# Selector products as 64-row pairs, the ninth tensor-product chunk in fp32, and new loop orders in a graph layer

**Trace summary.** The page is one execution under the profiler, slowest core; times in us unless marked ns, Lnnn a source line. Parts: engine busy times, 40 slices in busy tenths (PEclk is TensorE's granted clock), DMA queues, the critical chain, the costliest instruction groups (busy, mean ns, idle before and its releaser), DMA issues.

```text
span 2792.5 us, 46675 instructions
## 1 busy us (share of the span) xinstructions
PE 2376.8 (85%) x12225; PEld 1711.0 (61%) x12225; DVE 2494.8 (89%) x3345; ACT 1483.3 (53%) x2840; POOL 1921.2 (69%) x1744
## 2 busy tenths in 40 slices
PE   3111589999999999999999999999999999999833
PEld 2000256667677767777677767777677777777511
DVE  7676468999999999999999999999999999999835
ACT  2101255556566656666666656666566666666411
POOL 2552277777777777777777777777777777777230
PEclk8555689999999999999999999999999999999955
DMA  8975222444445444444444444445444445544431
GB/s 242 261 205 139 69 73 82 121 144 147 144 147 147 147 142 150 146 146 146 148 144 144 150 145 146 147 148 148 139 146 146 148 148 148 148 146 144 123 120 47
DMA packets 228907, 399.40 MB, mean 143 GB/s; under 512 B 62578, under 2 KB 93222, under 8 KB 228105
## 3 DMA queue, kind: packets, MB, share of 16 engines
q1 hardware_dynamic: 165910, 277.42, 31.7%
q0 software_dynamic: 53904, 110.47, 16.2%
q10 hardware_dynamic: 8794, 8.14, 0.9%
HBM read 312.90 MB, written 82.94 MB: 142 GB/s over the span
## 4 chain that ended last, share of the span: by engine, by line
PE 46%; DVE 17%; issue 9%; DMA 2%; POOL 2%; DVEq 1%; ACT 0%; SPq 0%; POOLq 0%
PE bank L1180 9%; PE bank L1182 8%; PE bank L1181 8%; DVE xa_t L1677 4%; PE bank L1208 4%; PE bank L1197 4%; DVE x_r L1752 2%; DVE z_l L1685 2%; PE bank L1187 2%; PE bank L1186 2%; PE bank L1262 2%; DVE val L1710 2%; PE bank L1230 2%; PE bank L1175 2%; PE bank L1157 1%
## 5 line engine op out<-in xcount | busy, mean ns | idle before, releaser
L790 POOL DMA_INDIRECT gathered<-xtab_d,src_g x784 | 867.2, 1106 | 295.5 <-issue 207.2
L790 POOL DMA_INDIRECT gathered<-qtab_d,dst_g x784 | 862.3, 1100 | 253.8 <-issue 242.1
L1180 PE MATMUL bank<-z_h,wt_h 128*128 128x512 f32 x1568 | 728.5, 465 | 14.0 <-DVE val L1710 13.9
L932 ACT ACTIVATE z_h<-xa_t 128x512 fp32r<-128x512 f32 x980 | 605.0, 632 | 183.3 <-DVE xa_t L1677 168.7
L1677 DVE TENSOR_TENSOR xa_t<-bank,r_r 128x512 f32<-128x512 f32 x980 | 653.5, 684 | 14.0 <-PE bank L1208 8.0
L1182 PE MATMUL bank<-z_h,wt_l 128*128 128x512 f32 x1568 | 620.8, 396 | 1.0 <-issue 1.0
L1181 PE MATMUL bank<-z_l,wt_h 128*128 128x512 f32 x1568 | 615.5, 393 | 0.0
L1685 DVE TENSOR_TENSOR z_l<-xa_t,z_h 128x1024 fp32r<-128x1024 f32 x392 | 474.3, 1210 | 32.9 <-ACT z_h L932 32.7
L1180 PEld LDWEIGHTS bank<-z_h,wt_h 128*128 128x128 f32 x1568 | 300.6, 192 | 116.3 <-issue 41.9
L1208 PE MATMUL bank<-s,sel 128*128 128x512 bf16 x980 | 349.3, 389 | 9.9 <-issue 7.4
L1182 PEld LDWEIGHTS bank<-z_h,wt_l 128*128 128x128 f32 x1568 | 294.8, 188 | 70.6 <-issue 1.9
(11 more groups left out here) (249 smaller groups left out, 4082.8 us busy)
## 6 DMA issues: line engine op xcount, KB each, us to landing
nrow_d<-x_r SPq DMA_DIRECT2D x196, 288.0 KB
ea<-in_ea_t SPq DMA_DIRECT2D x392, 128.0 KB, 2.9
exb<-exd_d SPq DMA_DIRECT2D x196, 256.0 KB
dmb<-exd_d SPq DMA_DIRECT2D x196, 256.0 KB
ea_c<-in_ea_t SPq DMA_DIRECT2D x56, 448.0 KB
gathered<-xtab_d,src_g POOLq DMA_INDIRECT x784
gathered<-qtab_d,dst_g POOLq DMA_INDIRECT x784
keep_c<-keep_d SPq DMA_DIRECT2D x56, 112.0 KB
```

The lines of the kernel that those rows point to most:

```text
L790: rows_in = pool.indirect_dma_start(rows[:, c % 4, k, :], None, table, bass.IndirectOffsetOnAxis(ap=picked[:, s, at:at + 1], axis=0))
L932: act.activation(z_h[:, c % 2, i, :], z[:, i, :], ACT.Copy).then_inc(zh_ok, 1)
L1180: pe.matmul(ps[:, :], wt_h[rows, w, :], high, start=start, stop=False)
```

**Timings so far.**

- median of 3 runs: 2789.64 us
- the profiled execution, span: 2792.5 us
- busy over the span: PE 2376.8 (85%), PEld 1711.0 (61%), DVE 2494.8 (89%), ACT 1483.3 (53%), POOL 1921.2 (69%)
- busy in 1500 to 1600 us: PE 99.26, PEld 73.10, DVE 98.60, ACT 62.11, POOL 77.70
- granted TensorE clock, 700 to 2600 us: 1.00
- chain that ended last, by engine: PE 46%; DVE 17%; issue 9%; DMA 2%; POOL 2%
- L942 ACT `kq_h` (scores_high), 196 times: mean 632 ns
- L1752 DVE scan (sum_values), 196 times: mean 1214 ns

**Task.**

```python
def tensor_product(x_e, sh, w, C):          # x_e [E,64], sh [E,9], w [E,128], C [64,9,128]
    acc = sh[:, 0:1] * (x_e @ C[:, 0, :])
    for s in range(1, S):
        acc = acc + sh[:, s:s + 1] * (x_e @ C[:, s, :])
    return acc * w
...
wk = mlp2(edge_features, k_w1, k_b1, k_w2, k_b2)
wv = mlp2(edge_features, v_w1, v_b1, v_w2, v_b2)
k = tensor_product(x_dst, edge_sh, wk, Cqk).reshape(-1, H, DQK)
v = tensor_product(x_dst, edge_sh, wv, Cv).reshape(-1, H, DV)
attn = jnp.einsum('ehd,ehd->eh', q[edge_src], k)
... # softmax over the edges of a node, weighted sum of v, W_out, W_self, batch norm
```

**Patch.**

- The four products of the first eight harmonics become two pairs: each pair is two matmuls on 64 rows (partitions 0 to 63 and 64 to 127, for which the harmonics are loaded twice), into the two halves of one two-bank tile. VectorE multiplies a pair in one instruction of 1024 columns. The tile is single: each spread waits for the `outer` of the one before (it waited for the one before that).
- The ninth chunk is no longer split in a high and a low part. Its half-sized coefficient matrices for keys and values lie on the two halves of the rows of one tile, and two fp32 matmuls (`ninth`) multiply them, placed behind `weights` of the next group. Its `outer_high`, its `outer_low` and its four matmuls go.
- The order of the calls in the loops of TensorE, ScalarE and VectorE is rewritten.

```diff
@@ -293,8 +297,12 @@
         both_max, d_two, rden = (in_tail(P, NT, H) for _ in range(3))
         w_two = hid[:, 0:2 * NT * H].rearrange("p (i t h) -> p i t h", i=2, t=NT)
 
-        bank = [ctx.enter_context(nc.psum_tensor(f"bank{i}", [P, G], F32)) for i in range(8)]
-        ps_xw, ps_hw, ps_s0, ps_s1, ps_k, ps_v, ps_qr, ps_att = bank
+        def bank_of(name):
+            return ctx.enter_context(nc.psum_tensor(name, [P, G], F32))
+        ps_xw, ps_hw = bank_of("ps_xw"), bank_of("ps_hw")
+        ps_s = ctx.enter_context(nc.psum_tensor("ps_s", [P, 2, G], F32))
+        ps_k, ps_v, ps_qr, ps_att = bank_of("ps_k"), bank_of("ps_v"), bank_of("ps_qr"), bank_of("ps_att")
+        bank = [ps_xw, ps_hw, ps_s[:, 0, :], ps_s[:, 1, :], ps_k, ps_v, ps_qr, ps_att]
 
 
         bad_step = sem("bad_step")
...
@@ -444,11 +452,12 @@
         CONSTS = [(iota_row, a["iota_row"]), (ident, a["ident"]), (upper, a["upper"]), (lower, a["lower"]),
                   (node_i, a["node_id"])]
         ALL_CONSTS = 16 * len(CONSTS)
-        WEIGHTS = [(sel_f, a["sel"]), (headones, a["headones"]),
+        sel_by_chunk = a["sel"].rearrange("k (j m) -> k j m", m=P)
+        WEIGHTS = [(sel_f[0:SP3, :, :], sel_by_chunk[:, bass.ds(0, NS, 2), :]),
+                   (sel_f[D:D + SP3, 0:2, :], sel_by_chunk[:, bass.ds(1, 2, 2), :]), (headones, a["headones"]),
                    (wt[:, CK:CK + 4, :], a["c_k"][0:8 * D, :].rearrange("(j p) o -> p j o", p=P)),
                    (wt[:, CV:CV + 4, :], a["c_v"][0:8 * D, :].rearrange("(j p) o -> p j o", p=P)),
-                   (wt[0:D, CK + 4, :], a["c_k"][8 * D:9 * D, :]), (wt[D:P, CK + 4, :], a["c_k"][8 * D:9 * D, :]),
-                   (wt[0:D, CV + 4, :], a["c_v"][8 * D:9 * D, :]), (wt[D:P, CV + 4, :], a["c_v"][8 * D:9 * D, :]),
+                   (w9kv[0:D, :], a["c_k"][8 * D:9 * D, :]), (w9kv[D:P, :], a["c_v"][8 * D:9 * D, :]),
                    (wt[0:D, W1KV, 0:D], a["k_w1"]), (wt[0:D, W1KV, D:P], a["v_w1"]),
                    (wt[D:P, W1KV, 0:D], a["k_w1"]), (wt[D:P, W1KV, D:P], a["v_w1"]),
                    (w2kv[0:D, :], a["k_w2"]), (w2kv[D:P, :], a["v_w2"]),
...
@@ -619,13 +628,15 @@
                 for half in range(2):
                     sp.dma_start(ea2[half * D:(half + 1) * D, c % 2, :], edges_t[:, bass.ds(group(j, c) * G, G)]
                                  ).then_inc(ea_in[c % 2], 16)
-                past(sp, shb_ps, j, c, 4, NJ)
+                past(sp, shb_ps, j, c, 4, NS)
                 hold()
                 if not isinstance(j, int) or c >= 2:
-                    landed(sp, s3_in, j, c - 2)
+                    landed(sp, s3_in, j, c - 2, 32)
                 hold()
-                sp.dma_start(s3[0:SP3, c % 4, :], sh3_d.rearrange("a s e -> (a s) e")[:, bass.ds(group(j, c) * G, G)]
-                             ).then_inc(s3_in[c % 2], 16)
+                for half in range(2):
+                    sp.dma_start(s3[half * D:half * D + SP3, c % 4, :],
+                                 sh3_d.rearrange("a s e -> (a s) e")[:, bass.ds(group(j, c) * G, G)]
+                                 ).then_inc(s3_in[c % 2], 16)
 
             def store_exponents(j, s):
                 done_batch(sp, bexp_ok, j, s, 2)
...
@@ -917,7 +929,7 @@
 
             def front_x(j, c):
                 done(act, xt_ps, j, c)
-                past(act, z_ok, j, c, 2, NJ)
+                past(act, z_ok, j, c, 2, NS)
                 act.activation(xt[:, c % 2, :], ps_xw[:, :], ACT.Copy).then_inc(xt_ok, 1)
 
             def front_h(j, c):
...
@@ -928,7 +940,7 @@
             def outer_high(j, c, i):
                 if i == 0:
                     past(act, acc_ps, j, c, 2)
-                done(act, z_ok, j, c, NJ, i + 1 - NJ)
+                done(act, z_ok, j, c, NS, i // 2 + 1 - NS)
                 act.activation(z_h[:, c % 2, i, :], z[:, i, :], ACT.Copy).then_inc(zh_ok, 1)
 
             def front_q(j, c):
...
@@ -978,6 +990,8 @@
                                b_turn[:, c // BG % 2, bass.ds(c % BG, 2, BG), :, :], ACT.Copy).then_inc(row_ok, 1)
 
             def body(j, c):
+                if live(j, c + 2):
+                    front_x(j, c + 2)
                 if live(j, c - 1):
                     scores_high(j, c - 1)
                 if live(j, c + 1):
...
@@ -985,28 +999,23 @@
                 s = batch_at(c, 8)
                 if live_batch(j, s):
                     batch_scores(j, s)
+                if live(j, c + 1):
+                    front_q(j, c + 1)
                 s = batch_at(c, 9)
                 if live_batch(j, s):
                     batch_exponents(j, s)
+                if live(j, c + 2):
+                    edge_high(j, c + 2)
                 if live(j, c + 1):
                     outer_high(j, c + 1, 0)
-                if live(j, c + 2):
-                    front_x(j, c + 2)
-                if live(j, c + 1):
-                    front_q(j, c + 1)
+                    weights_v(j, c + 1)
                     outer_high(j, c + 1, 1)
-                if live(j, c + 1):
-                    weights_v(j, c + 1)
                     outer_high(j, c + 1, 2)
                 s = batch_at(c, 10)
                 if live_batch(j, s):
                     batch_turned(j, s)
                 if live(j, c + 1):
                     outer_high(j, c + 1, 3)
-                if live(j, c + 2):
-                    edge_high(j, c + 2)
-                if live(j, c + 1):
-                    outer_high(j, c + 1, 4)
                 if live(j, c - LAG):
                     rows(j, c - LAG)
             steps(act, body)
...
@@ -1202,23 +1206,30 @@
             def spread(j, c, i):
 
                 if i == 0:
-                    landed(pe, s3_in, j, c)
-                if not isinstance(j, int) or c * NJ + i >= 2:
-                    done(pe, z_ok, j, c, NJ, i - 1 - NJ)
-                pe.matmul(bank[2 + (NJ * c + i) % 2][:, :], sel[:, i, :], s3[:, c % 4, :], start=True, stop=True
-                          ).then_inc(shb_ps, 1)
+                    landed(pe, s3_in, j, c, 32)
+                if not isinstance(j, int) or c * NS + i >= 1:
+                    done(pe, z_ok, j, c, NS, i - NS)
+                if i < 2:
+                    pe.matmul(ps_s[:, 0, :], sel[0:D, i, :], s3[0:D, c % 4, :], start=True, stop=True)
+                    pe.matmul(ps_s[:, 1, :], sel[D:P, i, :], s3[D:P, c % 4, :], start=True, stop=True
+                              ).then_inc(shb_ps, 1)
+                else:
+                    pe.matmul(ps_s[:, 0, :], sel[:, i, :], s3[:, c % 4, :], start=True, stop=True).then_inc(shb_ps, 1)
+
+            def ninth(j, c):
+                done(pe, z_ok, j, c, NS)
+                pe.matmul(ps_k[:, :], w9kv[0:D, :], z[0:D, NINTH, :], start=False, stop=False)
+                pe.matmul(ps_v[:, :], w9kv[D:P, :], z[D:P, NINTH, :], start=False, stop=False).then_inc(ninth_ps, 1)
 
             def products(j, c, i):
                 done(pe, zl_ok, j, c, NLOW, i // 2 + 1 - NLOW)
                 if i == 0:
                     past(pe, kq_ok, j, c, 1)
                     past(pe, val_ok, j, c, 1)
-                if i < 4:
-                    split_matmul(ps_k, CK + i, z_h[:, c % 2, i, :], z_l[:, c % 2, i, :], i == 0)
-                    split_matmul(ps_v, CV + i, z_h[:, c % 2, i, :], z_l[:, c % 2, i, :], i == 0)
-                else:
-                    split_matmul_last(ps_k, CK + i, z_h[:, c % 2, i, :])
-                    split_matmul_last(ps_v, CV + i, z_h[:, c % 2, i, :]).then_inc(acc_ps, 1)
+                split_matmul(ps_k, CK + i, z_h[:, c % 2, i, :], z_l[:, c % 2, i, :], i == 0, i == NF - 1)
+                mm = split_matmul(ps_v, CV + i, z_h[:, c % 2, i, :], z_l[:, c % 2, i, :], i == 0, i == NF - 1)
+                if i == NF - 1:
+                    mm.then_inc(acc_ps, 1)
 
             def scores(j, c):
                 done(pe, kql_ok, j, c)
...
@@ -1264,9 +1275,6 @@
                 tr.then_inc(row_ps, 1)
 
             def body(j, c):
-                if live(j, c + 1):
-                    spread(j, c + 1, 0)
-                    spread(j, c + 1, 1)
                 if live(j, c + 2):
                     x_turn(j, c + 2)
                 if live(j, c - 2):
...
@@ -1274,18 +1282,27 @@
                 if live(j, c + 1):
                     hidden(j, c + 1)
                     q_turn(j, c + 1)
-                for i in range(NJ):
-                    if live(j, c):
-                        products(j, c, i)
-                    if i + 2 < NJ and live(j, c + 1):
-                        spread(j, c + 1, i + 2)
-                    if i == 1 and live(j, c + 1):
-                        weights(j, c + 1)
-                    s = batch_at(c, 10)
-                    if i == 1 and live_batch(j, s):
-                        batch_turn(j, s, c)
-                    if i == 3 and live(j, c - LAG):
-                        row_turn(j, c - LAG)
+                if live(j, c):
+                    products(j, c, 0)
```

(124 more changed lines are left out.)

**Outcome.** Change in run time: +6.5%.

The changed kernel takes 2971.03 us (median of 4 runs, 2968.03 to 2976.95) against 2788.23 us of the kernel before on the same chip: ratio 1.0645, 95% interval 1.0626 to 1.0664. It is 183 us slower, 0.93 us for each of the 196 steps.

What follows compares the result with a forecast made beforehand. A ring of waits through VectorE (8.0 us) and TensorE (4.0 us) was taken to bound each step: 12.0 us, 0.83 more than 11.17, over 196 steps +163 us, giving 2945 us, range 2840 to 3010 us.

Steps and rivals of the forecast that it cites:

- this ring: Long loop, weigh to next weigh through VectorE and TensorE: 12.0 us a step, 0.83 more than 11.17; slower 0.87.
- VectorE's at about 10.3 us: VectorE's work per long-loop step: one 0.6 us operation lost, four outer products become two of double width; about 10.3 us.
- the first sum: TensorE's work per long-loop step: loses six times 0.23 us, gains an fp32 pair of 0.85 us; 10.6 us.
- TensorE's part of the ring: Second spread, 12 product matmuls, row turn 0.47 us, 0.5 us for shape change and latencies, before next weigh: 4.0 us.
- The wait for ScalarE: scores_high stands behind front_x, which waits for VectorE's last outer product; VectorE idles about 1.2 us each step.
- The single spread tile: TensorE's second spread must wait until VectorE ends the next group's first outer product, 8.0 us after weigh starts.
- VectorE's part of the ring: VectorE from weigh to the end of the next group's first outer product, idle time for ScalarE included: 8.0 us.
- the other terms: In VectorE's 8.0 us: three operations of 0.6, wait 1.2, scores_low 0.6, scan 1.15, outer_low 1.15, edge_low 0.65, outer product 1.2.
- The other side: Whole kernel: waits hide by overlap, TensorE sets the pace at 10.6 us, about 2680 us; chance of faster 0.09.
- The prediction's terms: Whole run: 12.0 us a step, 0.83 more than 11.17, over 196 steps: 163 us more.
- 0.2 us of batch work in the ring: VectorE's allowance for batches, between weigh and the end of the next group's first outer product: 0.2 us a step.

**Why the prediction was right.**

The kernel got 183 us slower (2971 us against 2788 us), and the prediction said slower, 2945 us. The main cause is that VectorE now idles 1.18 us in every step for ScalarE, inside a ring of waits that is longer than any engine's own work: with this wait alone taken away, by swapping two calls of ScalarE, the kernel took 2762 us. The prediction had worked out this ring ahead of the run. VectorE weighs group c-1, idles for ScalarE's scores_high, goes on to the first outer product of group c+1, TensorE then runs the second spread and two of the four chunks of products, and only then can VectorE weigh group c. In plain steps (no batch work) it takes 11.94 us; the old step was 11.17 us, in which TensorE hardly waited.

- **The work shrinks but does not set the time.** The prediction put TensorE's work at 10.6 us a step and VectorE's at about 10.3 us. With VectorE's wait taken away, the shortest steps were 10.65 to 10.73 us with TensorE full, so the first sum was right. With TensorE's part of the ring shortened and the wait for ScalarE (1.19 us) left, plain steps were 11.51 to 11.60 us, so the second was right too. In the changed kernel neither engine reaches its sum.
- **The wait for ScalarE.** Predicted 1.2 us a step, from the rule that ScalarE's first call, front_x, waits for VectorE's last outer product and scores_high stands behind it. Measured 1.18 us in a plain step, 232 us over the run. With the two calls swapped, and nothing else changed, the kernel took 2762 us, 209 us less than the changed one. With VectorE's order changed to fill the same wait, it took 2744 us. So this wait decides whether the change wins or loses.
- **The single spread tile and TensorE's part.** The second spread must wait for the first outer product, as both use the one tile. Predicted 8.0 us for VectorE's part of the ring and 4.0 us for TensorE's; measured 8.00 and 3.94 us in a plain step. The first agreement is partly luck: the 8.0 us has 0.2 us for batch work, which a plain step does not have, and the other terms were small by about as much. Moving TensorE's row_turn of 0.47 us out of its stretch, with all work kept, gave 86 us back (2885 us). So TensorE's stretch counts. Without ScalarE's wait TensorE waits for the tile only 24 us from 700 to 2600 us, so the tile being single costs little there; a version with two tiles was not tried.
- **The other side** was that overlap hides the waits and TensorE sets the pace at 10.6 us. It does not, because every link is a true dependency or program order. Even with ScalarE's link cut the kernel took 2744 to 2762 us and not 2680 us. The shortest steps are as short as that side said, but the average is 11.56 us: batch steps stay longer, and TensorE waits for gathered query rows (55 us from 700 to 2600 us, 3.8 us before). How much of the total that wait costs was not tested.
- **The terms that were too small, and one left out.** The prediction's terms give 163 us more, measured are 183 us. It took plain steps of 11.17 us for the old average and 0.2 us of batch work in the ring. By the starts of weigh, four of seven steps after are 11.93 us and the other three 13.12, 12.50 and 13.48 us where the clock stays up: 12.40 us on average, 0.47 us for batches. Before, five are 11.12 to 11.18 us and the others 12.72 and 11.70 us: 11.46 us. Batches were sized too small on both sides, and the two errors partly cancel. The prediction also left out the clock. Behind its new pause TensorE sometimes runs for 3 us at half clock, and such a step takes about 14 us. Keeping TensorE busier in the pause, by issuing the fp32 pair twice, brought the mean clock from 0.98 to 1.00 and gave 20 us back.
- **Where the 183 us lie.** From the first weigh to the last it is 2258 us before and 2444 us after, 186 us more. The first 20 steps lose nothing (233 and 230 us; the pipeline is still filling there). The other 175 lose 189 us: 0.94 x 175 = 165 us by the step lengths above, and the rest is about what the clock took: with the fp32 pair twice these 175 steps took 28 us less.

On the clock, the Trainium skill, "TensorE: Matmul & The Clock Gate", section "A second HAM failure mode: psum-queue depth-cycling", describes a kernel whose TensorE idles briefly between groups of matmuls, so that its clock swings between half and full rate and throughput is lost. The trace here agrees: the granted clock is 1.00, 0.50 and 1.00 within 13 us, and it falls behind a pause of 1.8 us.

**What to carry to other kernels.**

When loop orders are rewritten, write down each ring of program order and waits that leads from one step back to the same instruction, across all engines, and sum it. The longest ring sets the step, here even where every engine has less work than before. An instruction at the head of an engine's loop that waits for a late event delays all behind it, and if another engine wants one of those at once, moving it by one place can be worth more than the operations saved (here 209 us against some 0.5 us of TensorE work a step, about 100 us). Look for such a wait first in the idle time column of the profile's groups, then in the two engines' timelines of one step.

**What the runs showed of the hardware.**

- Less TensorE work made the kernel slower, more made it faster. With 7/8 of the fp32 pair left out it took 3142 us at a mean granted clock of 0.89; with the pair as it is, 2971 us at 0.98; with the pair twice, 2951 us at 1.00. The mean pauses of TensorE ahead of its second spread were 2.1, 1.4 and 0.6 us. From 700 to 2600 us the products behind the pause were slow in 113 of 141 steps, in 25 of 150 and in none. The low spell of about 3 us fell on the part of the step that everything waited for. The length of the pause does not decide alone: in the changed kernel, behind pauses of 1.7 to 2.2 us, the clock fell in 25 of 44 steps.
- Two fp32 matmuls of 512 columns on the two 64-row halves run side by side (their records start together): two records each, 0.43 us from start to start at full clock, so 0.85 us for the four records of the pair.
- The first product matmul behind a change from 64-row to 128-row shape took 0.43 us in the chain of waits, the next ones 0.23 us; behind the row turn, which stays at 128 rows, the first one took 0.23 us too. The Trainium skill, "TensorEngine Tiling (Array Packing)", section "Key Properties", says that a change of the tiling mode drains the engine. The trace agrees, at some 0.2 us in the chain.
